# Moving the output gates of a fused Q/U projection from GpSimd to VectorE, and one input sum behind another addition

### Which function is being tuned?

```python
Q = relu(x @ wq.T) / SCALE                  # 16 heads of 128
K = relu(x @ wk.T) / SCALE
V = x @ wv.T
U = silu(x @ wu.T)
KV = einsum('bhld,bhle->bhde', K, V)
O = einsum('bhld,bhde->bhle', Q, KV)
O = srms_norm(O) * U                        # "gate": this product
out = O @ wo.T
```

### Which lines change?

The gates of visit v-1 run on VectorE, three of them at the start of round 1 of visit v and the fourth at the start of round 2. The fourth sum of x (tx4), which stood at the start of round 1, stands behind that round's C11. GpSimd keeps the weight loads and sums, and no longer waits for the SiLU between visits: the loads wait for a product of TensorE, and the sums (slot_sums) only for their own loads.

```diff
--- before.py
+++ after.py
@@ -1282,40 +1282,6 @@
                                 inv[:, h % 2, :],
                                 ALU.mult).then_inc(s_vb, 1)
 
-            e.wait_ge(s_opw, 16 * E)
-            x_sum(e, 0, 1)
-            x_sum(e, 0, 2)
-            for r in range(NU + 1):
-                v, i = r // 4, r % 4
-                if v > 0 and i == 0:
-                    clamp(v - 1, 3)
-                    scale(v - 1, 2)
-                    scale(v - 1, 3)
-                if r < NU:
-                    if i == 1:
-                        x_sum(e, v, 4)
-                    elif i == 2:
-                        scale(v, 0)
-                    elif i == 3:
-                        scale(v, 1)
-                        clamp(v, 2)
-                        if v + 1 < NV:
-                            x_sum(e, v + 1, 1)
-                if r > 0:
-                    c22(r - 1)
-                if r < NU:
-                    c11(r)
-                    if i == 0:
-                        x_sum(e, v, 3)
-                    elif i == 2:
-                        clamp(v, 1)
-                    elif i == 3 and v + 1 < NV:
-                        x_sum(e, v + 1, 2)
-                    c12(r)
-                    if i == 1:
-                        clamp(v, 0)
-
-        def po_qu(e):
             def gate(v, h):
                 x = 4 * v + h
                 e.wait_ge(s_vb, x + 1)
@@ -1326,17 +1292,50 @@
                                 uf[:, h, :], ALU.mult
                                 ).then_inc(s_vo, 1)
 
-            for v in range(NV + 1):
-                if v > 0:
-                    for h in range(4):
+            e.wait_ge(s_opw, 16 * E)
+            x_sum(e, 0, 1)
+            x_sum(e, 0, 2)
+            for r in range(NU + 3):
+                v, i = r // 4, r % 4
+                if v > 0 and i == 0:
+                    clamp(v - 1, 3)
+                    scale(v - 1, 2)
+                    scale(v - 1, 3)
+                if v > 0 and i == 1:
+                    for h in range(3):
                         gate(v - 1, h)
+                elif v > 0 and i == 2:
+                    gate(v - 1, 3)
+                if r < NU:
+                    if i == 2:
+                        scale(v, 0)
+                    elif i == 3:
+                        scale(v, 1)
+                        clamp(v, 2)
+                        if v + 1 < NV:
+                            x_sum(e, v + 1, 1)
+                if 0 < r <= NU:
+                    c22(r - 1)
+                if r < NU:
+                    c11(r)
+                    if i == 0:
+                        x_sum(e, v, 3)
+                    elif i == 1:
+                        x_sum(e, v, 4)
+                    elif i == 2:
+                        clamp(v, 1)
+                    elif i == 3 and v + 1 < NV:
+                        x_sum(e, v + 1, 2)
+                    c12(r)
+                    if i == 1:
+                        clamp(v, 0)
+
+        def po_qu(e):
+            for v in range(NV):
                 g, k = v // 8, v % 8
                 if g < 3 and k < 2:
-                    if g > 0:
-                        e.wait_ge(s_p[4], KU + 32 * g)
-                    elif k == 0:
-                        e.wait_ge(s_p[4], KU)
-                    else:
+                    e.wait_ge(s_p[4], KU + 4 * v)
+                    if v == 1:
                         e.wait_ge(s_k1, KU)
                         e.wait_ge(s_v2, KU)
                         e.wait_ge(s_kvmm, 64)
@@ -1346,8 +1345,7 @@
                 elif g < 3 and k < 6:
                     slot_sums(e, g + 1, k - 2)
                 elif g == 3 and k < 7:
-                    if k == 0:
-                        e.wait_ge(s_p[4], KU + 96)
+                    e.wait_ge(s_p[4], KU + 4 * v)
                     e.dma_start(wop[:, k, :, :],
                                 fmap(wT["woT"])[:, :,
                                                 256 * k:256 * k + 256]
```

### What did one profiled run look like?

One profiled execution on the slowest core, in us unless ns is written; L12 is line 12 of the kernel. 1 busy time (PEld: TensorE's weight loads), 2 busy tenths in 40 slices (PEclk: granted clock), 3 DMA queues, 4 the chain that ended last, 5 costly groups with the idle time before them and its releaser, 6 DMA issues.

```text
span 4161.2 us, 70725 instructions; the slowest of 8 cores (4141.3 to 4161.2 us)
## 1 busy us (share of the span) xinstructions
PE 4013.1 (96%) x22688; PEld 2159.9 (52%) x22688; DVE 2706.1 (65%) x3343; ACT 1974.3 (47%) x3635; POOL 1172.1 (28%) x819
## 2 busy tenths in 40 slices
PE   6999999999999999999999799999999998999998
PEld 2444444477878788744444344444444443444443
DVE  3354556457677777645555788969897997466554
ACT  2222222256766667612222277777777774222332
POOL 1001104024353532200001343333334331333452
PEclk9999999999999999999999899999999998999999
DMA  9457835252534335485767535353535343233224
GB/s 217 84 137 157 175 139 104 93 137 79 139 106 118 104 111 143 124 214 166 206 189 194 139 82 131 82 132 85 129 84 129 89 130 92 95 102 104 100 94 139
DMA packets 405368, 528.22 MB, mean 127 GB/s; under 512 B 17139, under 2 KB 290932, under 8 KB 394948
## 3 DMA queue, kind: packets, MB, share of 16 engines
q1 hardware_dynamic: 297796, 399.43, 30.0%
q0 software_dynamic: 100432, 94.91, 15.6%
q10 hardware_dynamic: 6784, 29.36, 2.1%
HBM read 475.28 MB, written 126.48 MB: 145 GB/s over the span
## 4 chain that ended last, share of the span: by engine, by line
PE 84%; DMA 7%; DVE 4%; issue 3%; ACT 2%; SPq 1%; POOL 0%; DVEq 0%; ACTq 0%; POOLq 0%
PE pO L2511 11%; PE pXa L1994 7%; PE pXb L1994 7%; PE pW L1653 5%; PE pFa L633 5%; PE pFb L633 5%; PE pQY L1027 5%; PE pYa L1994 4%; PE pZ L1994 3%; PE pYb L1994 3%; PE pQXa L1027 3%; PE pQXb L1027 3%; PE pQXc L1027 3%; PE pQZ L1027 2%; PE pGa L633 2%
## 5 line engine op out<-in xcount | busy, mean ns | idle before, releaser
L2511 PE MATMUL pO<-waoT,opr 128*128 128x512 bf16 x2048 | 511.7, 380 | 0.0
L2071 ACT ACTIVATE wst<-pXa,wrt 128x128 bf16<-128x128 f32 x564 | 372.8, 1034 | 178.0 <-PE pXa L1994 178.0
L1653 PE MATMUL pW<-ou,wop 128*128 128x512 bf16 x2048 | 452.5, 380 | 0.0
L2071 ACT ACTIVATE wst<-pXb,wrt 128x128 bf16<-128x128 f32 x552 | 365.6, 1035 | 141.1 <-PE pXb L1994 141.1
L1468 POOL TENSOR_TENSOR ysum<-ybf 128x1024 bf16<-128x1024 bf16 x93 | 202.7, 2179 | 674.9 <-PE pXa L1994 345.3
L1325 POOL TENSOR_TENSOR oust<-osb,uf 128x512 bf16<-128x512 f32 x128 | 196.3, 1562 | 541.8 <-ACT uf L1156 541.8
L1653 PEld LDWEIGHTS pW<-ou,wop 128*128 128x128 bf16 x2048 | 197.6, 98 | 260.6 <-issue 32.0
L2511 PEld LDWEIGHTS pO<-waoT,opr 128*128 128x128 bf16 x2048 | 198.3, 98 | 233.6 <-issue 7.8
L1681 ACT ACTIVATE asq<-abuf 128x512 bf16<-128x512 f32 x128 | 80.4, 629 | 358.5 <-DVE abuf L1756 358.0
L1463 POOL TENSOR_TENSOR ysum<-ybf 128x1024 bf16<-128x1024 bf16 x93 | 215.7, 2320 | 58.9 <-DMA ybf<-ybf_s 58.8
L2352 POOL TENSOR_TENSOR psum_q<-psum_q,asq 128x512 f32<-128x512 f32 x112 | 136.7, 1220 | 314.7 <-ACT asq L2648 314.5
(11 more groups left out here) (326 smaller groups left out, 8778.9 us busy)
## 6 DMA issues: line engine op xcount, KB each, us to landing
ybf<-ybf_s SPq DMA_DIRECT2D x96, 1024.0 KB, 6.5
xb<-xbf_s SPq DMA_DIRECT2D x46, 2048.0 KB, 8.2
xs<-x_fm SPq DMA_DIRECT2D x128, 256.0 KB, 5.1
ys<-y_s SPq DMA_DIRECT2D x128, 256.0 KB, 2.8
y_s<-abuf SPq DMA_DIRECT2D x56, 512.0 KB, 7.9
z_fm<-a SPq DMA_DIRECT2D x52, 512.0 KB, 3.1
xbf_s<-xb SPq DMA_DIRECT2D x8, 2048.0 KB, 10.0
opst<-oprojh ACTq DMA_DIRECT2D x16, 1024.0 KB, 7.4
```

The costliest lines, as they stand in the source:

```text
L1653: mm = e.matmul(pW[:, n % 4, :], wop[:, k // 2, j, k % 2 * 128:k % 2 * 128 + 128], ou[c % 2][:, j, :], start=(j == 0), stop=(j == NCH - 1))
L2071: op = e.activation(dst[:, :, s0 + i], by_expert(src[:])[:, :, i], AF.Copy, scale=wrt[:, g, c + i:c + i + 1])
L2511: mm = e.matmul(pO2[:, n % 2, :], opr(ei)[:, k * 128:(k + 1) * 128], waoT(c)[:, ei, :], start=(ei == 0), stop=(ei == E - 1))
```

### How long did it take before?

| | before |
|---|---|
| median of 3 runs | 4169.82 us (4160.13 to 4213.06) |
| profiled execution | 4162.72 us, its slowest core spans 4161.2 us |
| spans of the 8 cores | 4141.3 to 4161.2 us |
| PE busy over the span | 4013.1 us (96%) |
| DVE / ACT / POOL busy | 2706.1 (65%) / 1974.3 (47%) / 1172.1 us (28%) |

### Faster or slower?

About level: a run takes 0.47% more time than it did.

The changed kernel takes 1.0047 times the time of the kernel before, with a 95% interval of 1.0031 to 1.0063: about 20 us more (0.0047 x 4162 us). Its runs lie between 4181.4 and 4185.8 us, those of before around 4162, without the runs of either kernel in which the cores of one die or of both ran at a lower granted clock: these pull the plain medians apart (4273.97 and 4166.84 us) and are left out of every ratio here, as are such cores of a profiled execution.

The account below looks back on a forecast made before the run. TensorE was taken to bound the stage; -7 us for the bursts and +4 us for the late fourth sum of x came to about nothing, so 4165 us was forecast, range 4143 to 4190.

Parts of the forecast that it names:

- within 2%: Outcome class for the whole kernel's time against the kernel before, given a chance of 0.97.
- 4 us lost in visits without weight sums: Fourth sum of x ending late in round 1, 0.1 to 0.2 us in some 28 visits, about 4 us.
- 7 us won in those with them: Weight sums in one burst per group, some 10 us a group instead of some 12: -7 us in the sum.
- What bounds the stage: TensorE, busy 863.2 of 888 us, bounds the stage; nothing to gain in a visit without weight sums.
- The whole loss that the weight sums cause in the kernel before: Twelve visits with weight sums: some 25 us lost, estimated at 37 us in all with a lower clock after the waits.
- VectorE's load: 128 gates move to VectorE at about 0.69 us each, an estimated 88 us; it stays below 85% busy.
- The late fourth sum of x: Round 1, behind gates, C22 and C11: ends near 1630.2, wanted at 1630.09; 0.1 to 0.2 us in some 28 visits.
- The price of the burst: Sums in one burst of about 35 us over five rounds: some 10 us a group, before some 12.
- Round 3: Among the burst's five rounds; the forecast gave it no cost, pricing only two rounds 2 and one round 1.
- The clock after the long waits: TensorE's lower clock after waits: counted in the 37 us loss before the change, no term in the burst's 10 us.
- Round 1 with the gates: The one round 1 of a burst where slowed gates stand ahead: 2 to 5 us expected.
- Two rounds 2: Rounds 2 that the burst behind the second load passes: 3.5 us expected in each of two.

### Why was the prediction wrong?

The forecast was no change: 4165 us in a range of 4143 to 4190. The measured ratio of 1.0047 (1.0031 to 1.0063) is small, and inside "within 2%", but it is a real loss of about 20 us, where 4 us lost in visits without weight sums and 7 us won in those with them had been set against each other.

**The main cause.** GpSimd, freed from the gates, has nothing left that paces its weight sums, and runs the sums of a group's four slots in one burst of about 39 us, through the rounds in which VectorE has most to do. With the gates and the fourth sum where the change puts them and only the release of the sums put back to one slot per visit, at the start of round 2, the kernel took 1.0009 times the time before (0.9996 to 1.0023) instead of 1.0047. The burst costs 18.6 us per group of eight visits above the pace of visits without sums, where the spread sums of the kernel before cost 11.8; three groups make 20.4 us more.

**What bounds the stage: right.** TensorE was taken as the bound, with nothing to gain in a visit without sums, and so it is: such a clean visit takes 26.3 us before and after. The whole loss that the weight sums cause in the kernel before, put at 37 us with the clock, was about right as well: three groups of 11.8 us are 35.4.

**VectorE's load: the gates cost it next to nothing.** The prediction put 88 us more on it. The gates took 0.68 us each in the median and 95.7 us in all, but VectorE was no busier in the end (630.6 against 634.0 us in the same 888 us, with 2% less of TensorE's work done in them), since gates on GpSimd no longer slow it. In a visit without weight sums the fourth sum of x fell from 2.3 to 1.2 us, as the prediction had it; the clamps of Q, which it left out, gave back three times as much.

**The late fourth sum of x: oversized.** It was to cost 0.1 to 0.2 us in some 28 visits, about 4 us. In clean visits TensorE doesn't wait for it at all; a wait of 0.2 us stands only beside the first weight loads of a group. With that sum put back at the head of its round, and the burst left, the time stayed at 1.0041 of the kernel before (1.0021 to 1.0061), and the waits moved to the addition C12 of the same round.

**The price of the burst: this step failed.** It was put at 10 us a group, less than the 12 us of the spread sums (measured 11.8): 3.5 us in each of two rounds 2, and 2 to 5 us in the one round 1 with the gates. It measured 18.6. That VectorE's operations would be held up by the sums and TensorE would wait behind them was right; where and how much was not:

- Round 3 was put at nothing. Two sums of x and the addition C22 stand in it, and all three were held up (2.96, 2.80 and 2.34 us instead of 1.22, 1.23 and 0.42), for a wait of 3.9 us in 23 of the 24 bursts. In a kernel with the sums packed two slots at a time, which never meet the three gates, a group still cost 16.4 us, with this wait in nearly every visit with sums.
- The clock after the long waits was left out of the burst's price. After the waits of 3.9 and 6.0 us the granted clock stood at 0.62 and 0.50, and the products behind them cost some 1.7 and 2.9 us more, nearly 5 us of that group's loss. In the kernel before, waits of 1.1 and 0.9 us cost no clock in eight of the twelve visits of the slowest core, and 1.7 us in the other four.
- Round 1 with the gates was put at 2 to 5 us. The three gates took 5.7 us instead of 1.9, and TensorE waited 4.5 us in ten of the 24 bursts of all cores and 6.0 to 6.4 us in the other 14. So most of these waits lie 1 us or more above the upper end. How dear this meeting is shows where it stands alone: with the sums released at round 1 in twelve visits, each of them took 7.9 us longer than a clean one, and the kernel 1.017 times the time before (1.0121 to 1.0219).
- Two rounds 2 at 3.5 us were too much. The burst began at the end of a round 1, ran 39 us and not 35, and ended in the next round 1, so it met one round 2 only, with waits of 1.6 and 0.9 us. In its place two of the three bursts on each core had a wait of 1.7 us at their head, which the prediction didn't have.

In the burst from 1140 to 1180 us, one of the dearest, this adds up: waits of 1.7, 1.6, 0.9, 3.9 and 6.0 us make 14.1 us, and the clock 4.6 us, together 18.7, of the 19.6 us by which its two visits (31.1 and 41.1 us) exceed two clean ones.

**Why VectorE slows.** The timelines show it without any model. The operations whose inputs all lie in SBUF become much longer beside a GpSimd sum: C22 takes up to 2.34 us instead of 0.43, a gate up to 2.61 instead of 0.68, a sum of x up to 2.96 instead of 1.22. The clamps of Q, with one input in SBUF, are among them (1.95 us instead of 0.23, and 1.70 instead of 0.29). Those with one input in PSUM (the scaling of O, C11, C12) keep their 0.69 and 0.41 us in the same burst. The Trainium skill, "SBUF — State Buffer", section "Who interferes with whom", says that a VectorE instruction with two SBUF inputs contends with a GpSimd instruction that reads SBUF. The Trainium skill, "SBUF — State Buffer", section "Summary: rules for kernel authors", adds that the second one to issue fully blocks until the first finishes. The trace agrees: with the sums released at round 2, a gate that started 0.05 us behind a 2.12 us GpSimd sum took 2.61 us, which is the 2.07 us left of the sum and 0.54 us more. By that rule an operation pays the rest of the sum beside it, so short operations pay most for their size: C22, of 0.43 us, was held up for 1.9 us, a gate for 1.3 us on average.

### What carries over to other kernels?

When work leaves an engine, ask what else that work was pacing. Here the gates had held GpSimd's background sums to one slot per visit and to a round in which they cost little; an explicit wait brings that back. Background work on GpSimd beside VectorE is to be priced round by round, the rounds that look harmless too: count VectorE's operations with all their inputs in SBUF that fall inside it, let each be held up by up to the length of one GpSimd instruction (here 1.3 to 1.9 us, with sums of 2.12), and add what TensorE's clock loses after the waits (here 1.7 us after one of 3.9, 2.9 after one of 6.0). Shares of busy time show none of this: VectorE was no busier in the slower kernel.

### What did the runs show of the hardware?

- GpSimd's sums lengthen as well when VectorE holds them up: 2.12 us alone, up to 3.11 us beside a sum of x or C22 in the burst, and 2.6 us each beside the three gates, which took 5.7 us instead of 1.9.
- A clamp of Q with a bf16 input and output of 128 x 256 took 2.06 us instead of 0.23 at the head of two of the three bursts, while the profile shows GpSimd issuing eight weight loads (5.9 us) and no sum yet, and TensorE waited 1.68 us behind it. The issue alone doesn't explain it: with the sums released later, the clamp at the same place beside the same issue took 0.52 us. What made the difference stays open.
- The release of one slot's four sums about 7 us sooner, at round 1 instead of round 2, raised a group's cost from 11.2 to 31.9 us.
- The same two waits of TensorE don't always cost the same clock. In the kernel before, waits of 1.1 and 0.9 us left the granted clock at 1.00 in a visit of 28.8 us, and were followed by 0.55 to 0.60 over 4 us in one of 30.5 us.
